# One-hots a tile later, a new order of the first loads, four walks over the expert tiles, and alternating halves of keys and values

### What is the reference?

```python
xn = _layernorm(x)                                   # x: 4 x 8192 x 1024
# s: linear attention block
h = layer_norm(xn); q, k, v = h @ qkv_w.T            # 16 heads of 64
q, k = elu(q) + 1, elu(k) + 1
kv = einsum('bhnd,bhne->bhde', k, v); ksum = k.sum(n)
attn = (q @ kv) / (q . ksum + 1e-6)
x1 = xn + attn @ proj_w.T + proj_b
s = x1 + gelu(layer_norm(x1) @ fc1_w.T + fc1_b) @ fc2_w.T + fc2_b   # hidden 4096
# g: mixture of experts on xn
shared = (silu(xn @ wg_s) * (xn @ wu_s)) @ wd_s      # 2 experts, mid 512
top-2 of 16 experts by softmax(xn @ router_w), weights normalised
routed = sum over the two of weight * ((silu(xn @ wg_r[e]) * (xn @ wu_r[e])) @ wd_r[e])   # mid 256
g = silu(shared + routed)
out = x + s * g
```

### What does the change do?

In the first stage the two halves of keys and values alternate (k0, v0, k1, v1), on TensorE, VectorE and ScalarE. The one-hots get eight buffers, TensorE multiplies them one tile later, and the factor (tile number, partition number) moves from the high one-hot (VectorE) to the low one (GpSimd). At the start three token tiles are loaded ahead of the router's and the value weights, the casts of the key weights are shared by ScalarE and VectorE, banks of means and biases are exchanged, and VectorE centres both halves of the key weights first. The routed tiles are visited by four walks of 22, 22, 14 and 21 tiles instead of three, with four weight buffers; the third of them lies in memory of fc1 until its walk ends. The first gathers are issued earlier, and fc1 comes in 16 half loads instead of 8. Some smaller units of the second stage are spread over more steps.

```diff
-UNITS = [("k_mean", 0, 0), ("k_mean", 0, 1), ("k_bias", 0, 0), ("k_bias", 0, 1), ("rw_mean", 0, 0)]
-UNITS += [("k", t, h) for h in range(2) for t in range(4)]
+UNITS = [("k_mean", 0, 0), ("k_bias", 0, 0), ("k_bias", 0, 1), ("k_mean", 0, 1)]
+UNITS += [("k", t, 0) for t in range(4)]
+UNITS += [("k", 0, 1), ("k", 1, 1), ("rw_mean", 0, 0), ("k", 2, 1), ("k", 3, 1)]
...
-    UNITS += [("k", _t, 0), ("k", _t, 1), ("v", _t, 0), ("v", _t, 1)]
+    UNITS += [("k", _t, 0), ("v", _t, 0), ("k", _t, 1), ("v", _t, 1)]
...
-WALKS = [0, 27, 53]
-TILE = [WALKS[s % 3] + s // 3 for s in range(RT)]
+WALK_LEN = [22, 22, 14, 21]
+WALKS = [sum(WALK_LEN[:b]) for b in range(4)]
+STEPS = [(b, r) for r in range(max(WALK_LEN)) for b in range(4) if r < WALK_LEN[b]]
+TILE = [WALKS[b] + r for b, r in STEPS]
+BUF = [b for b, r in STEPS]
+SHORT_END = STEPS.index((2, WALK_LEN[2] - 1))
+LAST_USE = {}
+for _s, (_b, _r) in enumerate(STEPS):
+    LAST_USE[_s] = STEPS.index((_b, _r - 1)) if _r else None
+
+FC1_AT = {8 + 4 * n: n for n in range(12)}
+FC1_AT.update({SHORT_END + 3 + 4 * n: 12 + n for n in range(4)})
...
-    ohl = [Zo.alloc(f"ohl{i}", [128, 128], BF16) for i in range(4)]
-    ohh = [Zo.alloc(f"ohh{i}", [128, 160], BF16) for i in range(4)]
+    ohl = [Zo.alloc(f"ohl{i}", [128, 256], BF16) for i in range(8)]
+    ohh = [Zo.alloc(f"ohh{i}", [128, 80], BF16) for i in range(8)]
...
-        load_x(0)
+        for t in range(3):
+            load_x(t)
         e.dma_start(out=_t3(rwf.ap(), 16), in_=_rows(rw)).then_inc(
             *count("rw_load", "rw_loaded", by=16))
-        load_x(1)
         for k in range(8):
             e.dma_start(out=wf_at("v", k), in_=wvT[k * 128:(k + 1) * 128, :]).then_inc(
                 *count(f"wv_load{k}", "wv_loaded", k, by=16))
-        load_x(2)
...
         for tile in range(4, NT):
             product("k", tile, 0)
+            product("v", tile, 0)
+            accumulate(tile - 1)
             product("k", tile, 1)
-            accumulate(tile - 1)
-            product("v", tile, 0)
             product("v", tile, 1)
...
-            if IDS_AT <= tile < IDS_AT + 16:
-                for n in range(4 * (tile - IDS_AT), 4 * (tile - IDS_AT) + 4):
+            if IDS_AT < tile < IDS_AT + 17:
+                for n in range(4 * (tile - IDS_AT) - 4, 4 * (tile - IDS_AT)):
                     w.wait_ge("slot_low", n)
                     w.wait_ge("slot_high", n)
-                    t.matmul(pb[7][:, 260:420], ohl[n % 4].ap(), ohh[n % 4].ap(), start=False,
-                             stop=False).then_inc(*count("pe", "ids", n))
+                    for part in range(2):
+                        last = t.matmul(pb[7][:, 260 + 80 * part:340 + 80 * part],
+                                        ohl[n % 8].ap()[:, part * 128:(part + 1) * 128],
+                                        ohh[n % 8].ap(), start=False, stop=False)
+                    last.then_inc(*count("pe", "ids", n))
...
+        for k in range(1, 8, 2):
+            w.wait_ge("wk_loaded", k)
+            v.tensor_copy(wk.ap()[:, k * D:(k + 1) * D], wf_at("k", k)).then_inc(
+                *count("dve", "wk_cast", k))
...
         centre("k", 0)
-        centre_router()
-        for t in range(3):
-            stats(t)
+        centre("k", 1)
+        stats(0)
         keys(0, 0)
-        centre("k", 1)
+        stats(1)
         features(0, 0)
         norm(0)
+        keys(1, 0)
+        stats(2)
...
-            if n >= 4:
-                w.wait_ge("ids", n - 4)
-            g.tensor_scalar(ohl[n % 4].ap(), iotab.ap(), rsm.ap()[:, low * 32 + i:low * 32 + i + 1],
-                            None, op0=ALU.is_equal).then_inc(*count("pool", "slot_low", n))
+            if n >= 8:
+                w.wait_ge("ids", n - 8)
+            a = rsm.ap()[:, low * 32 + i:low * 32 + i + 1]
+            g.tensor_scalar(ohl[n % 8].ap()[:, 0:128], iotab.ap(), a, float(i), op0=ALU.is_equal,
+                            op1=ALU.mult).then_inc(*count("pool"))
+            g.tensor_scalar(ohl[n % 8].ap()[:, 128:256], iotab.ap(), a, c_of(C_PCOL),
+                            op0=ALU.is_equal, op1=ALU.mult).then_inc(*count("pool", "slot_low", n))
...
+        def gather_weights(j):
+            if LAST_USE[j] is not None:
+                w.wait_ge("routed_down", LAST_USE[j], 1)
+            elif j == 0:
+                w.wait_ge("fq", NG * 8 - 1)
+            elif j == 3:
+                w.wait_ge("y1_stored", NO - 4)
+                w.wait_ge("h2", NO - 4)
...
-            if j >= 4 and j % 4 == 0 and j // 4 - 1 < 8:
-                c = j // 4 - 1
+            if j in FC1_AT:
+                c, h = FC1_AT[j] // 2, FC1_AT[j] % 2
                 w.wait_ge("proj", 2 * NO - 1)
-                g.dma_start(out=fc1.ap()[:, c * HID:(c + 1) * HID],
-                            in_=fc1T[c * 128:(c + 1) * 128, :]).then_inc(
-                    *count(f"fc1_load{c}", "fc1_loaded", c, by=16))
+                g.dma_start(out=fc1.ap()[:, c * HID + h * 2048:c * HID + h * 2048 + 2048],
+                            in_=fc1T[c * 128:(c + 1) * 128, h * 2048:h * 2048 + 2048]).then_inc(
+                    *count(f"fc1_load{c}", "fc1_part", c, h, by=16))
+                if h:
+                    count.same(("fc1_loaded", c), ("fc1_part", c, 1))
```

More of the change, by code:

```diff
@@ L324, in write_program @@
     Zc = Mem(nc, zr, ztop)
-    wrb = [Zc.alloc("wrb0", [128, 6144], BF16)]
+    wrb = [Zc.alloc(f"wrb{i}", [128, 6144], BF16) for i in range(2)]
+    wrb += [Mem(nc, yreg + 48 * KB, yreg + 64 * KB).alloc("wrb2", [128, 6144], BF16)]
+    xg = [Zc.alloc(f"xg{i}", [128, D], BF16) for i in range(4)]
+    wrb += [Zc.alloc("wrb3", [128, 6144], BF16)]
     xgt = [Zc.alloc(f"xgt{i}", [128, D], BF16) for i in range(2)]
-    xg = [Zc.alloc(f"xg{i}", [128, D], BF16) for i in range(4)]
     sr = [Zc.alloc(f"sr{i}", [128, 256], BF16) for i in range(2)]
     mr = [Zc.alloc(f"mr{i}", [128, 256], BF16) for i in range(2)]
-    wrb += [Zc.alloc(f"wrb{i}", [128, 6144], BF16) for i in (1, 2)]
     sgs = [Zc.alloc(f"sgs{i}", [128, 512], BF16) for i in range(2)]
@@ L547, in tensor, with router_mean @@
             count.same(("unit", "k_bias", 0, h), ("bias", "k", 7, h))
[L548 to L553, removed]
+        def router_mean():
+            w.wait_ge("rw_loaded")
+            bank = free(("rw_mean", 0, 0))
+            for k in range(8):
+                last = t.matmul(bank[:, 0:16], onesf.ap(), rwf.ap()[:, k * 16:(k + 1) * 16],
+                                start=k == 0, stop=k == 7)
+            last.then_inc(*count("pe", "unit", "rw_mean", 0, 0))
         def product(kind, tile, h):
@@ L760, in tensor @@
                 turn_kv()
-            if 6 <= s < 10:
-                for r in range(4 * (s - 6), 4 * (s - 6) + 4):
+            if s in KV_ROWS:
+                for r in range(*KV_ROWS[s]):
                     project_kv(r)
@@ L841, in routed_gate_up @@
                 last = t.matmul(pb[4][:, :], xgt[j % 2].ap()[:, c * 128:(c + 1) * 128],
-                                wrb[j % 3].ap()[:, c * 512:(c + 1) * 512], start=c == 0, stop=c == 7)
+                                wrb[BUF[j]].ap()[:, c * 512:(c + 1) * 512], start=c == 0, stop=c == 7)
             last.then_inc(*count("pe", "routed", j))
@@ L950, in centre @@
         def centre(kind, h):
-            weights, bank = (wk, pb[h]) if kind == "k" else (wv, pb[5 + h])
+            weights, bank = (wk, pb[3 * h]) if kind == "k" else (wv, pb[5 + h])
             w.wait_ge("mean", kind, 7, h)
@@ L1016, in vector @@
         centre("k", 0)
-        centre_router()
-        for t in range(3):
-            stats(t)
+        centre("k", 1)
+        stats(0)
         keys(0, 0)
-        centre("k", 1)
+        stats(1)
         features(0, 0)
         norm(0)
-        stats(3)
[L1025 to L1029, removed]
+        keys(1, 0)
+        stats(2)
+        features(1, 0)
+        keys(2, 0)
+        norm(1)
+        keys(0, 1)
+        features(2, 0)
+        keys(1, 1)
+        norm(2)
+        features(0, 1)
+        centre_router()
+        stats(3)
         keys(3, 0)
-        keys(0, 1)
+        features(1, 1)
         features(3, 0)
[L1033 to L1036, removed]
+        keys(2, 1)
         centre("v", 0)
-        keys(2, 1)
         keys(3, 1)
@@ L1212, in slot_high @@
             i, high = n // 2, (I1, I2)[n % 2]
-            if n >= 4:
-                w.wait_ge("ids", n - 4)
+            if n >= 8:
+                w.wait_ge("ids", n - 8)
             elif n == 0:
                 w.wait_own()
[L1217 to L1222, removed]
+            v.tensor_scalar(ohh[n % 8].ap(), row.ap()[:, R_J:R_J + 80], small(high)[:, i:i + 1], None,
+                            op0=ALU.is_equal).then_inc(*count("dve", "slot_high", n))
         for t in range(4, NT):
             keys(t, 0)
-            keys(t, 1)
             if t + 3 < NT:
@@ L1229, in vector @@
             features(t, 0)
+            keys(t, 1)
             if t + 2 < NO:
```

(80 more changed lines are left out.)

21 lines of the change are left out of this document (11 added, 10 removed).

### What did one profiled run look like?

How to read it: one execution, slowest core, us unless ns; L and a number is a source line. 1 busy time by engine, 2 the same in 40 slices (tenths; PEclk the granted TensorE clock), 3 DMA queues, 4 the chain that set the end, 5 groups by cost and what they waited for, 6 DMA issues and landing times.

```text
span 2526.5 us, 33205 instructions; the slowest of 8 cores (2487.4 to 2526.5 us)
## 1 busy us (share of the span) xinstructions
PE 2276.0 (90%) x11317; PEld 1065.8 (42%) x11543; DVE 1057.9 (42%) x1789; ACT 841.7 (33%) x1361; POOL 573.4 (23%) x540
## 2 busy tenths in 40 slices
PE   2899998677889997959799998999999999999998
PEld 1355544333334443424344444444444444444443
DVE  1767779555478871212122222204233140423314
ACT  1243433222378872313233332332221313222130
POOL 2003332222444412213122222202111020211102
PEclk8899999899899998979899999999999999999999
DMA  8385654222439649697746546743223141322312
GB/s 197 87 174 129 138 129 89 62 63 49 72 72 159 134 134 173 153 109 143 172 118 159 128 115 139 149 119 117 67 84 108 45 140 42 117 67 84 109 59 84
DMA packets 188149, 283.41 MB, mean 112 GB/s; under 512 B 88080, under 2 KB 113040, under 8 KB 184784
## 3 DMA queue, kind: packets, MB, share of 16 engines
q0 software_dynamic: 58496, 116.97, 26.6%
q1 hardware_dynamic: 129488, 164.31, 21.8%
HBM read 467.84 MB, written 71.04 MB: 213 GB/s over the span
## 4 chain that ended last, share of the span: by engine, by line
PE 75%; DMA 9%; DVE 6%; issue 3%; SPq 2%; POOL 2%; ACT 1%; DVEq 0%; POOLq 0%; ACTq 0%
PE pb L894 18%; PE pb L912 17%; PE pb L564 13%; DMA wrb<-wr,widx 7%; PE pb L792 6%; PE pb L841 5%; PE pb L748 4%; PE pb L806 4%; PE pb L704 4%; PE pb L860 2%; DVE bst L968 1%; POOL ohl L1770 1%; PE pb L829 1%; DVE kp L993 1%; DVE fk L1002 1%
## 5 line engine op out<-in xcount | busy, mean ns | idle before, releaser
L894 PE MATMUL pb<-h2t,fc 128*128 128x512 bf16 x2008 | 443.8, 381 | 6.1 <-DVE h2t L1414 3.8
L912 PE MATMUL pb<-fc,ge 128*128 128x512 bf16 x2006 | 441.0, 379 | 2.2
L894 PEld LDWEIGHTS pb<-h2t,fc 128*128 128x128 bf16 x2048 | 201.0, 98 | 247.7 <-issue 7.9
L912 PEld LDWEIGHTS pb<-fc,ge 128*128 128x128 bf16 x2048 | 200.4, 98 | 241.6
L1691 ACT ACTIVATE ge<-pb,f1c 128x512 bf16<-128x512 f32 x256 | 175.9, 687 | 295.6 <-PE pb L894 295.6
L564 PE MATMUL pb<-wk,xt 128*128 128x512 bf16 x993 | 248.6, 402 | 25.9 <-DVE wk L957 22.8
L564 PE MATMUL pb<-wv,xt 128*128 128x512 bf16 x998 | 231.8, 381 | 4.0 <-DVE wv L957 2.3
L841 PE MATMUL pb<-wrb,xgt 128*128 128x512 bf16 x612 | 162.0, 405 | 76.2 <-DMA wrb<-wr,widx 75.2
L1434 DVE SCALAR_TENSOR_TENSOR th<-th,acc 128x1024 f32<-128x1024 f32 x32 | 39.1, 1223 | 381.3 <-ACT th L1702 381.3
L1911 POOL TENSOR_TENSOR tt<-tt,y1d 128x1024 f32<-128x1024 f32 x32 | 67.8, 2118 | 525.5 <-DVE tt L1440 525.5
L1858 POOL DMA_INDIRECT wrb<-wr,widx x79 | 78.4, 992 | 476.5 <-PE pb L829 475.9
(11 more groups left out here) (191 smaller groups left out, 2837.1 us busy)
## 6 DMA issues: line engine op xcount, KB each, us to landing
xb<-x SPq DMA_DIRECT2D x64, 512.0 KB, 4.4
xt<-xT POOLq DMA_DIRECT2D x24, 1024.0 KB, 13.1
yr_d<-yr SPq DMA_DIRECT2D x79, 256.0 KB, 2.2
xo<-x SPq DMA_DIRECT2D x32, 512.0 KB, 3.5
out<-xo SPq DMA_DIRECT2D x32, 512.0 KB, 2.6
xn_d<-xn SPq DMA_DIRECT2D x32, 256.0 KB, 2.6
y_d<-y SPq DMA_DIRECT2D x32, 256.0 KB, 4.2
h_d<-h SPq DMA_DIRECT2D x32, 256.0 KB, 3.3
```

Of the source, the lines that this page charges most:

```text
L894: last = t.matmul(pb[m % 4][:, :], fc1.ap()[:, c * HID + o * 128:c * HID + o * 128 + 128], h2t.ap()[:, c * 512:(c + 1) * 512], start=c == ...
L912: last = t.matmul(pb[4 + 2 * (i % 2) + h][:, :], ge.ap()[:, k * 512 + q * 128:k * 512 + q * 128 + 128], fc2.ap()[:, k * D + h * 512:k * D ...
```

### How fast was the old version?

| | before |
|---|---|
| median of 3 runs | 2582.69 us (2524.02 to 2710.48) |
| profiled execution | 2528.1 us |
| its span, slowest core | 2526.5 us (the cores: 2487.4 to 2526.5) |
| TensorE (PE) matmul busy | 2276.0 us, 90% |
| VectorE (DVE), ScalarE (ACT), GpSimd (POOL) busy | 1057.9, 841.7, 573.4 us |
| chain of waits | PE 75%, DMA 9%, DVE 6% |
| first and last start of a routed product (L841) | 960.8 and 1615.7 us |
| PE busy from 450 to 500 us, granted clock | 37.84 us, 0.90 |
| PE busy from 0 to 100 us | 44.24 us |

### Did it help?

The edit saved 3.2% of the run time.

The changed kernel took 2447.8 us (median of 4 runs, 2440.1 to 2456.0), 0.968 of the kernel before, with a 95% interval from 0.961 to 0.975: a gain of 3.2%, some 80 us.

The account below looks back on a forecast made before the run. TensorE, busy 90% of the span, was taken as the bound, so its idle time and slow clock could be won. 52 + 13 + 18 + 40 + 8 - 3 - 5 = 123 us off 2528 gave about 2405 us, range 2365 to 2465.

Parts of the forecast that it names:

- alternation of key and value halves: First stage: alternating keys and values shortens the accumulation's slack but removes no TensorE work; 0, risk 5 us.
- one-hots a tile later, faster products behind them: First stage: a tile of products hides 52 of 55.4 us of waits; faster key products give 13 of 14.8.
- start: Kernel start: centred-weights stall mostly goes (18 us), shared casts give 5, nearly full VectorE gives back 5; net 18.
- routed tiles: Routed stage: fourth buffer and fc1 halves save 40 of 75 us, faster products 8, one walk more costs 3.
- The way named for the time to end not faster: Start and routed stage: DMA queues limit, waits only move; alternation starves accumulation in all 60 tiles; about 2520 us.

### Why was the prediction right in its direction and too large?

The prediction was 2405 us, 123 us off 2528, in a range of 2365 to 2465; the kernel took 2447.8 us, inside the range, with about 80 us won. The main cause of the gain is the new one-hots: with them alone TensorE reached the queries 59 us earlier than before, of 79 us that the whole change had won by the start of fc1 (the MLP's first product). The main cause of the shortfall is two parts of the same change that cost time, the alternation of key and value halves and the early weight gathers: with both undone fc1 started 32.0 us earlier. The sum by stages, on the median core:

| part | predicted | measured |
|---|---|---|
| one-hots a tile later, faster products behind them | 52 + 13 = 65 | 59.0 |
| start | 18 | 19.6 |
| alternation of key and value halves | -5 | -18.9 |
| queries and projection | 0 | 3.5 |
| opening of the routed stage | nothing | -23.0 |
| routed tiles | 40 + 8 - 3 = 45 | 39.2 |
| sum | 123 | 79.4 |

- One-hots, multiplied a tile later from eight buffers. Right in mechanism, and nearly in size: TensorE's waits for them went from 55.4 to 12.1 us with this part alone, and the key products from 435 to 393 ns. The prediction took off 52 of 55.4 us of waits; 12.1 stayed, 6.8 of them for GpSimd and 5.3 for VectorE. GpSimd needs two operations of 757 and 840 ns for each one-hot in the changed kernel.
- Start. Right in size: the stall behind the second half of the centring, 22.8 us, is gone, TensorE is busy 61.4 us of the first 100 instead of 44.2, and the waits for ScalarE's casts still cost 22.2 us, 2.4 less, not 5: the cast of the last block of key weights begins at 34.7 us, where it was 34.3, and the casts wait for the loads. The 19.6 us are the difference of two kernels in the start of the queries (all but the alternation, 593.2, and the one-hots alone, 612.8); the part was not run alone. In the first stage itself the same two kernels are 16.5 us apart when the accumulation of tile 4 begins.
- Alternation of key and value halves. This step failed: "0, risk 5" was 18.9 us at the queries, of which 13.3 were left at fc1. The prediction said that the alternation only shortens the slack of the accumulation (the product that sums keys and values of the tile before). It cost nothing in the ordinary tiles. It cost 12 us in tiles 35 to 44, where VectorE also does the router's steps and is busy 82.7 us of 100, and 5 us in tiles 60 and 61, where TensorE waits for GpSimd's diagonal matrices. The accumulation waited 15.9 us in all, and the eight key products after such a wait took 2.9 us instead of 1.9. With the halves grouped again the queries began 18.9 us earlier. Moving only the accumulation back by one product won 7.1 us by the queries, but only 1.6 of the 12 in tiles 35 to 44, where waits for banks came in its place. So the slack that the prediction named is the smaller part; which engine's order loses the rest stays open.
- Opening of the routed stage. This step was missing. The diff issues the first weight gathers earlier, which the sum did not price at all. With three of them in the DMA queues, stores of 256 KB landed in 15 to 26 us instead of 2.4, ScalarE could not reuse the memory of y1 (an output of the second stage, which these stores write to DRAM), and TensorE waited 22 to 38 us on every core. With only the first gather early and the other three issued when the stores had landed, the stores landed in 4 to 6 us, the routed products began 30.7 us earlier, and fc1 18.8 us; with the halves grouped in both kernels the same edit gave 18.7 us.
- Routed tiles. Right in mechanism: the mean wait of a core for gathered weights fell from 50.5 to 9.1 us, and with three walks and three buffers instead of four it was 38.5. The size, 39.2 us for 45, is flattered: part of it is paid in the row above, as the early gathers bring the first weights before this stretch begins. Both rows together are 16.2 us, and with the gathers late the stretch from the first shared product to fc1 was 33.3 us shorter than before, which is the better measure of what walks, buffer and halves of fc1 bring. The prediction had also taken its 75.2 us of waits from the core with most of them. One walk more cost 1.57 MB on the software queue (116.97 to 118.54 MB), too little to see.
- The way named for the time to end not faster, at 2520 us, was that waits for DMA only move and that the alternation eats the one-hots' gain. The alternation did cost, and part of the wait for gathers at the opening only moved; but undoing both won 32 us by fc1, not 115, because the alternation was free in all but a dozen tiles, and the fourth buffer did remove its waits.

With both losses undone the median core took 2388.6 us, 113 less than the 2501.6 of the kernel before beside it. That is the prediction's 123 without 10. The changed kernel's median core is 86 us below 2501.6, so the two steps account for 27 of the 37 us missed; the 10 that stay are not traced further.

Where the loss at the opening comes from is also what the Trainium skill says of queues ("DMA: Bandwidth & Descriptors", section "Issuing engines are not separate DMA queues"): transfers issued by any engine run on the same 16 DMA engines and interleave. The trace agrees: with gathers issued by GpSimd in flight, SyncE's stores of 256 KB landed after 15 to 26 us instead of 2.3 to 2.4. The same page's "Rules for kernel authors" advise to issue a DMA early and wait for it late; here that helped the first gathers and cost the stores in front of which they were put, and issuing three of the four later left the waits for weights where they were (mean 10.5 us a core against 9.1).

### What carries over to other kernels?

When a large load is issued earlier, look at which small stores are then behind it and who waits for them, not only at who waits for the load: three gathers ahead of the last stores cost 17 us net. When the order of work in a tile is changed, price it in the tiles where another engine is fullest (here ten tiles with router steps and two at the end of the stage), not in the average tile, where it was free. And when a part of a change has no purpose that you can price, give it a term in the sum all the same, since both misses were lines of the diff that got none or nearly none.

### What did the runs show of the hardware that was not expected?

A transposing load (a DMA that turns a 128 x 1024 block while it loads it) can hold its issuing engine for long. In the kernel before, the 32 of them take SyncE 1.3 to 2.0 us each in the median, yet single ones up to 38.4 us; in the changed kernel one took 37.6, the slowest landed 65.8 us after its issue, and TensorE of core 7 was idle for 52.2 us. The DMA engines count as busy meanwhile but move little (core 7, 1050 to 1095 us; the last three columns are granted clock, DMA share and GB/s):

```profile
1050.00:1095.00 45.00, 0.00 (x0) 0.00 (x0) 0.00 (x0) 0.00 (x0) 0.00 (x0) 0.52 1.14 63
```

63 GB/s at a DMA share of 1.14, where 159 GB/s went at 0.79 from 875 to 925 us. Gathers and one half load of fc1 were in flight with it. Every kernel of this case has such an issue in its profile, the longest of each between 25.8 and 38.4 us, in five of the eight kernels on core 7; in the kernel before, on core 6, one wait for gathered weights was of 26.2 us while such loads were being issued. In the runs the slowest core was on average 30.0 us above the median core in the changed kernel and 38 to 39 us in the kernel before. What triggers it was not tried.

TensorE's granted clock in these 45 idle us is 0.52, close to the lower of its two levels of 1.2 and 2.4 GHz, and the eight routed products behind the pause take 3.62 us, where eight before it took 1.89. This agrees with what the Trainium skill tells of the clock gate ("TensorE: Matmul & The Clock Gate", "Part 1: The HAM clock gate"), that an idle TensorE falls back to the lower clock.
